# A three-stage transformer layer in float32: tokens laid out side by side and loaded on two queues, the first normalisation in halves, and the first expert's product issued ahead of the gate's logits

### Which function is being tuned?

```python
def ffn(x, Wg, bg, W1, b1, W2, b2):          # 8 experts, hidden 512, top 2
    gate = softmax(x @ Wg + bg)
    scores, idx = top_k(gate, 2)
    scores = scores / (scores.sum(-1) + 1e-8)
    combine_w = einsum('bsk,bske->bse', scores, one_hot(idx, 8))
    output = 0
    for e in range(8):                        # every expert, on all tokens
        h = gelu(x @ W1[e] + b1[e])
        output = output + (h @ W2[e] + b2[e]) * combine_w[..., e:e+1]
    return output

# x: (4, 1024, 128) float32, 16 heads of 8, softmax attention with rotary embedding
x = x + 0.5 * ffn(layernorm(x), ...)
x = x + attention(layernorm(x), ...)
x = x + 0.5 * ffn(layernorm(x), ...)          # the same weights again
```

### What was edited?

- Neighbouring tokens share a partition: token p*4 + t of a chunk lies in tile t of partition p, in the loads of both chunks and the final store. The rotary table is read in that order (`turn_table`), its output written to match.
- The first chunk is loaded as two halves, by SyncE and by ScalarE; ScalarE's queue brings the first expert's W1 too. The first expert's W2 is issued behind the second expert's weights, and the small biases ahead of them.
- Layer normalisation of both FFNs has statistics, root and wait in halves of two tiles.
- In the first FFN, PE makes the first expert's first product (all passes) before logit bias and logits. VectorE splits that W1 by itself, in parts, before the low part of the transposed tokens; the second expert's split and W2's follow, then the gate's shift.
- The gate's exponential of the first chunk moves from ScalarE to GpSimd (a power), ahead of the second chunk's roots in GpSimd's order. GELU's table is loaded once, early.
- The first chunk's gate weights are computed behind `hidden_low` of the first expert, are transposed into a row of `y_ps` behind the first expert's second product, and copied out in ScalarE's body of the third expert; the store of the rows waits for that.
- `BUSY_FFN[0]`, the filler products ahead of the first transposes, goes from 4 to 3.

The diff, without moves of semaphores that only change scope:

```diff
...
 SPLIT_AHEAD = 3
-SPLIT_BY_ACT = 0, 2
+SPLIT_BY_ACT = 2,
 GATE_AT = 1
 BIASES = E * HC + E
-BUSY_FFN = 4, 12
+BUSY_FFN = 3, 12
 BUSY_LOGITS = 1, 3
...
         dve.wait_ge(*filled[table])
-        dve.scalar_tensor_tensor(out, bank, kept.b_qk[:, w:w + 1], kept.rope[:, table, part(h)],
+        dve.scalar_tensor_tensor(by_tile(out), by_tile(bank), kept.b_qk[:, w:w + 1], turn_table(kept, table, h),
                                  ALU.add, ALU.mult).then_inc(read[table][0], 1)
...
     dve.tensor_tensor(kept.low[m][:, part(h)], b, high.bitcast(F32), ALU.subtract).then_inc(kept.low_ready[m], 1)
+def turn_table(kept, table, h):
+    return kept.rope[:, table, part(h)].rearrange("p (s t) -> p t s", t=QT)
+def by_tile(ap):
+    return ap.rearrange("p (t s) -> p t s", t=QT)
 def keep_busy(pe, out, left, right, n):
...
         constants_loaded = ph.sem("constants_loaded")
-        x_first = ph.sem("x_first")
+        x_first = [ph.sem(f"x_first{n}") for n in range(2 * first)]
         x_rest = ph.sem("x_rest")
...
         FILLED = 4 * first
-        t_uses = [("xn", -1), ("gate", -1)]
+        t_uses = [("xn", -1)] + [("gate", -1)] * (not first)
         for k in range(NCH):
...
             return k * (E - 1) + e
+        def half(n):
+            return range(n * CT // 2, (n + 1) * CT // 2)
+        def columns(n):
+            return slice(n * CT // 2, (n + 1) * CT // 2)
         def tokens(k):
...
                 body(k, first_chunk=k == 0, last=k == NCH - 1)
+        def load_x(eng, n):
+            rows = ffn["x"][0:CH, :].rearrange("(p t) d -> p t d", p=P)
+            eng.dma_start(x_all[:, 0:CH].rearrange("p (t d) -> p t d", d=D)[:, columns(n), :],
+                          rows[:, columns(n), :]).then_inc(x_first[n], 16)
+        def load_w1(eng, e):
+            eng.dma_start(w_raw[:, e % W_RING, 0:F], ffn["W1"][e]).then_inc(w1_first if e == 0 else w_loaded[e % W_RING], 16)
+        def load_w2(eng, e):
+            eng.dma_start(w_raw[:, e % W_RING, F:2 * F].rearrange("p (c d) -> p c d", d=D),
+                          ffn["W2"][e].rearrange("(c p) d -> p c d", p=P)).then_inc(w_loaded[e % W_RING], 16)
+        def w_count(e):
+            return 32 * (e // W_RING + 1) - 16 * (e % W_RING == 0)
+        def split_count(e):
+            return (3, 2)[e] if e < 2 else e + 2
+        W1_PART, W2_PART, BOTH = slice(0, F), slice(F, 2 * F), slice(0, 2 * F)
         block = ctx.enter_context(nc.Block())
...
         def _(sp):
             def store_rows(k):
-                sp.wait_ge(t_drained, t_use("gate", k - 1) + 1)
+                if first and k == 0:
+                    sp.wait_ge(gate_taken, 1)
+                else:
+                    sp.wait_ge(t_drained, t_use("gate", k - 1) + 1)
                 sp.dma_start(c_dram[k], c_rows[:, :]).then_inc(c_stored, 16)
...
             if first:
-                sp.dma_start(x_all[:, 0:CH].rearrange("p (t d) -> p t d", d=D),
-                             ffn["x"][0:CH, :].rearrange("(t p) d -> p t d", p=P)).then_inc(x_first, 16)
+                load_x(sp, 0)
                 sp.dma_start(kept.cst[:, :], ffn["constants"]).then_inc(constants_loaded, 16)
...
                     if e >= W_RING:
-                        sp.wait_ge(w_split, e - W_RING + 1)
-                    sp.dma_start(w_raw[:, e % W_RING, 0:F], ffn["W1"][e]).then_inc(w_loaded[e % W_RING], 16)
-                    sp.dma_start(w_raw[:, e % W_RING, F:2 * F].rearrange("p (c d) -> p c d", d=D),
-                                 ffn["W2"][e].rearrange("(c p) d -> p c d", p=P)).then_inc(w_loaded[e % W_RING], 16)
+                        sp.wait_ge(w_split, split_count(e - W_RING))
+                    if e > 0:
+                        load_w1(sp, e)
+                        load_w2(sp, e)
                     if e == 0:
...
                         sp.dma_start(kept.wg[:, :], ffn["Wg"]).then_inc(loaded, 16)
+                    if e == 1:
+                        load_w2(sp, 0)
                     if e == 2:
                         sp.dma_start(x_all[:, CH:].rearrange("p (t d) -> p t d", d=D),
-                                     ffn["x"][CH:, :].rearrange("(t p) d -> p t d", p=P)).then_inc(x_rest, 16)
+                                     ffn["x"][CH:, :].rearrange("(p t) d -> p t d", p=P)).then_inc(x_rest, 16)
                     if e == E - 3:
...
                     sp.dma_start(kept.wo[0::ROWS, g, :], ffn["Wo"][g * P // G:(g + 1) * P // G, :]).then_inc(kept.att_loaded, 16)
-                sp.wait_ge(w_split, E)
+                sp.wait_ge(w_split, split_count(E - 1))
                 sp.dma_start(kept.att_w_raw, ffn["W"].rearrange("m d n -> d m n")).then_inc(kept.att_loaded, 16)
...
                 sp.wait_ge(t_drained, t_use("y", 0) + 1)
-                sp.dma_start(out_dram.rearrange("(t p) d -> p t d", p=P),
+                sp.dma_start(out_dram.rearrange("(p t) d -> p t d", p=P),
                              x_all[:, tokens(0)].rearrange("p (t d) -> p t d", d=D)).then_inc(stored, 16)
...
             def root(k):
-                pool.wait_ge(var_ready, k + 1)
-                pool.tensor_tensor(rstd[:, :], var_eps[:, :], kept.half_power[:, :], ALU.pow).then_inc(rstd_ready, 1)
+                for n in range(2):
+                    pool.wait_ge(var_ready, 2 * k + n + 1)
+                    pool.tensor_tensor(rstd[:, columns(n)], var_eps[:, columns(n)], kept.half_power[:, columns(n)],
+                                       ALU.pow).then_inc(rstd_ready, 1)
             def exponential(k):
...
             root(0)
-            if not first:
-                exponential(0)
             if first:
...
                 fill_spread(pool, kept)
+            exponential(0)
             for k in range(1, NCH):
...
             def layernorm_stats(k):
+                for n in range(2):
+                    if first and k == 0:
+                        dve.wait_ge(x_first[n], 16)
+                    for t in half(n):
+                        step(dve.bn_stats(stats[:, t, :], x_all[:, k * CH + t * P:k * CH + (t + 1) * P]))
+                    settled()
+                    for t in half(n):
+                        step(dve.bn_aggr(mean_var[:, t, :], stats[:, t, :]))
+                    settled()
+                    dve.tensor_scalar(var_eps[:, columns(n)], mean_var[:, columns(n), 1], EPS, None, ALU.add).then_inc(var_ready, 1)
+            def layernorm_apply(k):
                 for t in range(CT):
-                    step(dve.bn_stats(stats[:, t, :], x_all[:, k * CH + t * P:k * CH + (t + 1) * P]))
-                settled()
-                for t in range(CT):
-                    step(dve.bn_aggr(mean_var[:, t, :], stats[:, t, :]))
-                settled()
-                dve.tensor_scalar(var_eps[:, :], mean_var[:, :, 1], EPS, None, ALU.add).then_inc(var_ready, 1)
-            def layernorm_apply(k):
-                dve.wait_ge(rstd_ready, k + 1)
-                for t in range(CT):
+                    if t in (half(0)[0], half(1)[0]):
+                        dve.wait_ge(rstd_ready, 2 * k + 1 + t // (CT // 2))
                     dve.tensor_scalar(xn[:, t, :], x_all[:, k * CH + t * P:k * CH + (t + 1) * P], mean_var[:, t, 0:1],
...
                 dve.tensor_tensor(x_all[:, tokens(k)], x_all[:, tokens(k)], t_ps[:, :], ALU.add).then_inc(t_drained, 1)
+            highs = [0]
+            def split_high(e, at):
+                dve.tensor_copy(w_hi[:, e, at], w_raw[:, e % W_RING, at]).then_inc(w_high, 1)
+                highs[0] += 1
             def split(e):
...
                 else:
-                    dve.wait_ge(w_loaded[e % W_RING], 32 * (e // W_RING + 1))
-                    dve.tensor_copy(w_hi[:, e, :], w_raw[:, e % W_RING, :]).then_inc(w_high, 1)
-                    dve.wait_ge(w_high, sum(n not in SPLIT_BY_ACT for n in range(e + 1)))
-                dve.tensor_tensor(w_lo[:, e, :], w_raw[:, e % W_RING, :], w_hi[:, e, :].bitcast(F32),
+                    dve.wait_ge(w_loaded[e % W_RING], w_count(e))
+                    split_high(e, BOTH)
+                split_low(e, BOTH)
+            def split_low(e, at):
+                dve.wait_ge(w_high, highs[0])
+                dve.tensor_tensor(w_lo[:, e, at], w_raw[:, e % W_RING, at], w_hi[:, e, at].bitcast(F32),
                                   ALU.subtract).then_inc(w_split, 1)
-            if first:
-                dve.wait_ge(x_first, 16)
             layernorm_stats(0)
             layernorm_apply(0)
+            if first:
+                dve.wait_ge(w1_first, 16)
+                split_high(0, W1_PART)
+                split_low(0, W1_PART)
             transposed_low(0)
+            if first:
+                split(1)
+                dve.wait_ge(w_loaded[0], w_count(0))
+                split_high(0, W2_PART)
+                split_low(0, W2_PART)
             gate_shift(0)
             if first:
-                split(0)
-                split(1)
+                split(2)
             gate_places(0)
```

(73 more changed lines are left out.)

### Where does the old version spend its time?

The page is one execution under the profiler, slowest core; times in us unless marked ns, Lnnn a source line. Parts: engine busy times, 40 slices in busy tenths (PEclk is TensorE's granted clock), DMA queues, the critical chain, the costliest instruction groups (busy, mean ns, idle before and its releaser), DMA issues. The chain is left out here.

```text
span 299.4 us, 3944 instructions; the slowest of 8 cores (298.3 to 299.4 us)
## 1 busy us (share of the span) xinstructions
PE 284.7 (95%) x1322; PEld 191.3 (64%) x1322; DVE 228.7 (76%) x427; ACT 195.1 (65%) x297; POOL 38.4 (13%) x38
## 2 busy tenths in 40 slices
PE   7888999999999998799999999999989999999995
PEld 3566888888888876476554544555434567788873
DVE  3589999777879999899899898888620363667775
ACT  1598787887786633730666676676779526988771
POOL 4010081000100002690000010001000016100000
PEclk9799999999999999999999999999999999999999
DMA  5755907132110221031110012000000000064201
GB/s 142 227 138 96 334 26 157 27 70 70 36 37 35 42 45 29 2 44 29 27 35 0 16 25 49 2 0 10 0 2 9 2 1 0 2 177 69 36 1 35
DMA packets 14373, 15.61 MB, mean 52 GB/s; under 512 B 2130, under 2 KB 8954, under 8 KB 14226
## 3 DMA queue, kind: packets, MB, share of 16 engines
q1 hardware_dynamic: 14354, 15.37, 21.3%
HBM read 12.70 MB, written 0.31 MB: 43 GB/s over the span
## 5 line engine op out<-in xcount | busy, mean ns | idle before, releaser
L780 ACT ACTIVATE ffn_h<-ffn_h_ps,kept_b_col 128x512 f32<-128x512 f32 x96 | 61.1, 689 | 28.3 <-PE ffn_h_ps L102 25.9
L631 DVE TENSOR_TENSOR ffn_h_lo<-ffn_h,ffn_h_hi 128x1024 fp32r<-128x1024 f32 x48 | 58.4, 1222 | 20.4 <-ACT ffn_h_hi L786 20.2
L1389 ACT ACTIVATE kept_region<-attn_all_ps 128x512 f32<-128x512 f32 x96 | 50.5, 606 | 30.7 <-PE attn_all_ps L1500 30.4
L102 PE MATMUL ffn_h_ps<-kept_turned,kept_w_hi 128*128 128x512 f32 x192 | 65.0, 404 | 0.9 <-ACT ffn_h L780 0.8
L1248 DVE TENSOR_REDUCE kept_neg_max_part<-attn_all_ps 128x1 f32<-128x512 f32 x96 | 60.1, 682 | 7.1 <-PE attn_all_ps L1464 7.0
L786 ACT ACTIVATE ffn_h_hi<-ffn_h 128x1024 fp32r<-128x1024 f32 x48 | 50.8, 1063 | 1.0 <-PE ffn_y_ps L102 1.0
L102 PEld LDWEIGHTS ffn_h_ps<-kept_turned,kept_w_hi 128*128 128x128 f32 x192 | 36.5, 191 | 11.4 <-ACT ffn_h L780 2.3
L102 PE MATMUL ffn_y_ps<-ffn_h_hi,kept_w_hi 128*128 128x512 f32 x96 | 38.7, 404 | 0.8 <-DVE ffn_h_lo L631 0.8
L102 PE MATMUL ffn_h_ps<-kept_turned,kept_w_lo 128*128 128x512 f32 x96 | 37.9, 406 | 0.2 <-DVE kept_w_lo L647 0.2
L102 PE MATMUL ffn_y_ps<-ffn_h_lo,kept_w_hi 128*128 128x512 f32 x96 | 37.7, 393 | 0.0
L102 PE MATMUL ffn_y_ps<-ffn_h_hi,kept_w_lo 128*128 128x512 f32 x96 | 37.6, 391 | 0.0
(11 more groups left out here) (174 smaller groups left out, 329.8 us busy)
## 6 DMA issues: line engine op xcount, KB each, us to landing
ffn_c_wide<-combine_weights SPq DMA_DIRECT2D x24, 256.0 KB, 4.3
kept_region<-in_W SPq DMA_DIRECT2D x16, 256.0 KB, 5.6
kept_rope<-in_rope SPq DMA_DIRECT2D x1, 1024.0 KB, 8.9
kept_x_all<-in_x SPq DMA_DIRECT2D x2, 256.0 KB, 4.9
kept_turned<-kept_high_k SPq DMA_DIRECT2D x24, 16.0 KB
kept_region<-in_W SPq DMA_DIRECT2D x1, 320.0 KB, 6.7
kept_first_query<-kept_high_q SPq DMA_DIRECT2D x4, 64.0 KB, 2.0
attn_query<-kept_high_q SPq DMA_DIRECT2D x4, 64.0 KB, 2.2
```

Source lines behind the costliest of these rows:

```text
L102: ins = pe.matmul(out, lhs[a], rhs[b], start=start and n == 0, stop=stop and n == len(pairs) - 1)
L631: dve.tensor_tensor(h_lo[:, i % 2, c], h[:, i % H_RING, c], h_hi[:, i % 2, c].bitcast(F32), ALU.subtract).then_inc(lo_ready, 1)
L780: act.activation(h[:, i % H_RING, c, :], h_ps[:, c, :], ACT.Gelu_apprx_tanh, bias=kept.b_col[:, e * HC + c:e * HC + c + 1]).then_inc(gelu_ ...
L1389: act.activation(prob[:, k % 2, pair * PAIR + n, :], s_bank(g * EXPS + PAIR * p + n), ACT.Exp, scale=SCALE).then_inc(exp_done, 1)
```

### How long did it take before?

| | |
|---|---|
| measured, median of 3 (range) | 301.02 us (300.51 to 301.05) |
| the profiled execution: its own time | 301.22 us |
| its span, slowest core | 299.4 us (cores 298.3 to 299.4) |
| PE busy | 284.7 us, 95% |
| VectorE (DVE) busy | 228.7 us, 76% |
| ScalarE (ACT) busy | 195.1 us, 65% |
| GpSimd (POOL) busy | 38.4 us, 13% |
| DMA | 15.61 MB in 14,373 packets, of which 2,130 under 512 B and 8,954 under 2 KB |
| costliest groups | ACT gelu 61.1 us, DVE `h_lo` 58.4 us, DVE max of the scores 60.1 us, PE first product, high weights, 65.0 us |

### Did it help?

New time over old: 1.0354, so slower.

| | before | after |
|---|---|---|
| measured, median | 300.86 us (300.51 to 301.18, 6 runs) | 311.31 us (310.54 to 312.00, 5 runs; a sixth took 337.31 us) |
| ratio after / before | | 1.0354 (95%: 1.0323 to 1.0386) |
| span of the profiled execution, slowest core | 299.4 us | 309.7 us (cores 304.2 to 309.7) |
| core 4: PE starts the first second product | 24.64 us | 24.40 us |
| core 4: attention's first statistics | 115.36 us | 125.18 us |

The change makes the kernel 10.5 us slower; 300.0 us was predicted. Core 4 is one of the two slowest cores in the second profile, and the rows of before are its rows. On it the first second product starts 0.24 us earlier, and from there to the end of the first FFN the kernel loses 10.06 us (100.78 instead of 90.72). The attention loses 0.92 us more (127.74 instead of 126.82), the second FFN gives 0.4 us back.

What follows compares the result with a forecast made beforehand. From the first expert's second product at 24.64 us, held by VectorE's low part, PE runs without a gap, so moving that point moves the end. Sum -1.5 + 1.0 - 0.5 = -1.0 us: 300.0 us, range 298.2 to 302.2 us.

Steps and rivals of the forecast that it cites:

- the first expert's product starts near 7.5 us: First FFN's start: W1 split early and no logits ahead bring the first expert's product from 11.38 us to near 7.5 us.
- VectorE, not PE, sets the first second product: First FFN: VectorE's low part of the hidden values sets 24.64 us; only the gate's weights, about 1.1 us, move behind it.
- a gain of 1.5 us: First FFN: roots end near 21 us, PE is released near 23 us instead of 24.64; gain 1.5 us, not 4.
- the shift was put at 12.5 us: First FFN's gate: the shift done at about 12.5 us, then GpSimd's exponential of 6.12 us, then roots ending near 21 us.
- the rows leave near 28 us: First chunk's gate rows leave about 5 us behind PE's release, return about 5 us later; VectorE waits near 33 us.
- PE's slack: First FFN behind PE's release: most of the delay from late gate rows and seventh expert's weights was to fall into it.
- PE waits 1 us: First FFN behind PE's release: 1 us of PE wait was allowed for the late rows and weights, as a loss.
- the strongest way to the other side: First FFN: PE idles from about 19 us, half clock about 4 us, rows stop it 2 us; 302.2 us; slower: 0.27.
- the sum: Whole kernel: -1.5 + 1.0 - 0.5 = -1.0 us, from earlier release, PE wait, and second FFN with final store.
- the second FFN gives 0.4 us back: Second FFN: its halved normalisation returns 0.4 us.
- the final store 0.1: Kernel's end: the contiguous final store returns 0.1 us.

### Why was the prediction wrong?

**The main cause.** The change lets the first chunk's gate leave too late. In the changed kernel the gate's rows are stored at 28.8 to 31.3 us, depending on the core, instead of 20.3 to 21.6 us. VectorE was busy for 31.4 of the 32 us from 20 to 52 us before; now it waits 2.5 to 5.7 us for the rows and 0.8 to 2.6 us for the seventh expert's weights, which are loaded behind them. PE then waits for VectorE, 2.1 to 2.2 us of it at one place near 59 us, and on four of the eight cores runs at half its clock for some 3 us after that wait. With the gate alone moved ahead, into a time in which PE idles anyway, all these waits go. This was run on another chip, beside the changed kernel and the kernel before: on the die whose clock was undisturbed there, 4.45 of the 8.6 us of span that the cores lose come back (3.7 of 7.7 us by the measured times: 308.35 instead of 312.03 us, with 304.29 us before the change). It is the largest share, but only about half of the loss.

**Where the rest went.** PE runs out of work at about 20 us, idles 3.4 to 5.0 us until VectorE's low part arrives, and then runs at a granted clock of 0.50 for some 3 to 6 us. With this idle time filled by throwaway products on top of the earlier gate, the clock stays at 1.00 there, and 1.7 us more of those spans come back; the measured time hardly moves (308.22 us). Filled alone, without the gate moved, it left the spans 7.3 us above the kernel before, on a chip where the unaltered change was not run, as PE then only waited for VectorE later. The last 2.15 us are the rotary table, which the new order of the tokens reads with a stride: with the table handed over in the new order as well, the cores took 299.65 us against 299.35 us of the kernel before. This last share compares two chips.

**Point by point:**

- Predicted: the first expert's product starts near 7.5 us, not 11.38. Right in kind: 7.8 to 8.65 us, 2.4 to 3.3 us earlier than on the same core before.
- Predicted: VectorE, not PE, sets the first second product, and GpSimd's exponential holds up the second chunk's roots until near 21 us, which leaves a gain of 1.5 us. Right in mechanism: with the roots put ahead of the exponential PE was released at 21.8 to 23.0 us instead of 23.1 to 24.4 us. The size was off: on core 4 the product starts 0.24 us earlier and not 1.5. There the exponential starts at 14.2 us, where the shift was put at 12.5 us, and takes 7.04 us, where 6.12 us was taken from the second FFN; the roots end at 22.6 us and VectorE waits 2.02 us for the first of them. On core 7 it takes 6.12 us, the roots end at 21.8 us, and the wait is 0.59 us.
- Predicted: the rows leave near 28 us and VectorE waits for them near 33 us; most of that falls into PE's slack, and PE waits 1 us. This is the step that failed. On core 7 the rows left at 30.3 us, since the product ahead of their transposition ran at half the clock (5.3 instead of 2.9 us from 23.6 us on), and VectorE started behind them at 35.0 us. The slack was counted once, up to the next product, though VectorE had no free time to catch up, and its waits of 3.3 and 2.6 us add up. From the first second product to the end of the first FFN core 4 lost 10.06 us, and the core that lost least 5.8 us, where 1 us was allowed; about 1.5 us of that belongs to the strided read below (with the other losses mended, the quickest core took 92.1 us for this part with the stride and 90.6 us without).
- Given as the strongest way to the other side: PE idles from 19 us on, its clock falls to half for about 4 us, the late rows stop it for 2 us, 302.2 us. All of it happened, on all eight cores, and was given as the less likely case. It lacked the half clock behind PE's second idle time, and the strided read.
- The strided read of the rotary table was not in the sum: a term put at nothing without a reason. Each operation takes 1.12 instead of 0.75 us. Four of the six stand at the end of the first FFN, where VectorE is busy for nearly all of the time (PE waits 1.1 us), and two lie on the way into the attention: PE idles 1.90 instead of 1.13 us there, and its clock then falls on all eight cores. The attention took 0.92 us longer on core 4, and 2.7 us longer on core 7, where the clock stayed at half longest. With the table read contiguously PE's idle time there is 1.13 us again, without a fall, and the attention took 126.7 to 126.8 us, as before the change. The Trainium skill, page SBUF — State Buffer, section "Door 1: The DMA port swizzle", says that each access that crosses to a new line of 16 bytes pays a penalty; a stride of four fp32 values is 16 bytes, and the trace agrees, with 1.12 against 0.75 us.
- Predicted: the second FFN gives 0.4 us back, the final store 0.1. Right in size: together 0.4 us (56.8 instead of 57.2 us on core 4); what each brought was not told apart.

### What carries over to other kernels?

When work is moved behind a point to let that point come earlier, follow what the work feeds, all the way through store, read back and the loads that queue behind them, to the engine that has no free time: its slack is spent by the sum of the waits, not by the first. An engine that is freed earlier than its supplier idles, and on PE idle time of 1.9 us and more was in most places here paid twice, once as a wait and once as a halved clock. A new layout is costed at every reader of every table in that order, also far from the place it was made for.

### What did the runs show of the hardware that was not expected?

- The same kernel before took 300.9, 304.3, 308.0 and 311.2 us on four chips. In its runs on the latter three the cores of one die were granted about 0.98, 0.955 and 0.94 of the clock, those of the other about 1.00 or 0.99.
- On one of these chips, in the run with the gate back at its old time, core 5 was granted 0.81 in several stretches of 4 us in which PE was busy for all of it (30 to 38 and 46 to 54 us).
- PE's idle time did not always bring a lower clock behind it. An idle time of 3.40 us was followed by a granted clock of 1.00 on one core, one of 3.43 us by 0.50 on another; waits of 2.1 to 2.2 us near 59 us were followed by a fall on four cores of eight. What makes the difference is not shown.
- A power on GpSimd takes longer with more elements: 1.02 us for 128x4 and 6.12 us for 128x36. In the changed kernel the same instruction took 6.12 or 6.13 us on five cores and 7.03 or 7.04 us on three. VectorE was busy for 5.0 to 5.6 us beside the one and for 5.5 us beside the other, so its work is not what tells them apart; the cause is open.
- One operand with a stride of 16 bytes takes VectorE's operation on 128x512 fp32 from 0.75 to 1.12 us.
